# Query block of a transformer stack: two root chains, two sets of normalised tiles, and the opening of the cross-attention moved into it

## The edit

The query block takes its statistics, root and refinement in two halves of eight tiles each, the first half ahead of the second half's statistics, and has two sets of normalised tiles that chunks use in turn. The identity matrix is loaded between the second and third chunk of x. These parts of the cross-attention block are now in the query block: the first two context loads (SP), the zeroed and constant tiles (GpSimd), the high parts of the weights (ACT, before its second chunk), their rests (GpSimd instead of DVE, after the last normalised tile), the first two batches' context high parts (ACT, before its third chunk), their rests and the first batch's spread queries (GpSimd). In the cross-attention block the matmuls of the last key's values now follow the first key projection instead of standing first, and the DVE operation on them follows that batch's rests.

```diff
+def cross_attention_opening(m):
+
+    o = {"wks": m.sb("xa_wks", [P, 4, D], F32R), "wvs": m.sb("xa_wvs", [P, 4, D], F32R), "pad": m.sb("xa_pad", [P, 8]),
+         "ctx": m.sb("xa_ctx", [P, 2, 2, 2, S]), "cs": m.sb("xa_cs", [P, 2, 2, 2, SE], F32R),
+         "v": m.sb("xa_v", [P, 4, 2, G, 65]), "qbd": m.sb("xa_qbd", [P, 2, 2, G, P], F32R)}
+    for name in "eps_set rows_zeroed ones_ready pad_ready wh_ready wl_ready ch_pad_ready ch_ready cr_ready q_ready".split():
+        o[name] = m.sem("xa_" + name)
+    o["ctx_loaded"] = [m.sem(f"xa_ctx_loaded{i}") for i in range(2)]
+    return o
+
+
+def load_context(sp, io, o, i, slot):
+    sp.dma_start(o["ctx"][:, slot, 0, :, :], io["ctxT"][0:P, bass.ds(i * 2, 2), :]).then_inc(o["ctx_loaded"][slot], 16)
+    for r in (0, 64):
+        sp.dma_start(o["ctx"][r:r + 64, slot, 1, :, :],
+                     io["ctxT"][P:DC, bass.ds(i * 2, 2), :]).then_inc(o["ctx_loaded"][slot], 16)
+
+
+def spread_queries(pool, o, w, qs, b, par):
+    msk = w["c_mask8s"][:].unsqueeze(1).unsqueeze(3).to_broadcast([P, 2, 8, L])
+    for a in range(2):
+        src = qs[:, a, :, bass.ds(b * L, L)].unsqueeze(2).to_broadcast([P, 2, 8, L])
+        dst = o["qbd"][:, par, a].rearrange("p (h j) (e q) -> p h (j e) q", h=2, q=L)
+        pool.tensor_tensor(dst, src, msk, ALU.mult).then_inc(o["q_ready"], 1)
+
+
+def rest_of_context(pool, o, b, par, slot):
+    pool.wait_ge(o["ch_ready"], b * 2 + 2)
+    pool.tensor_tensor(o["cs"][:, par, 1, :, 0:S], o["ctx"][:, slot, :, par, :], o["cs"][:, par, 0, :, 0:S],
+                       ALU.subtract).then_inc(o["cr_ready"], 1)
+
+
+def query_phase(nc, io, xs, qs, finite, o, xw, csum, eps, load_early):
...
-        xn = p.sb("qa_xn", [P, 4, D])
+        xn = p.sb("qa_xn", [P, 2, 4, D])
...
+                if c == 1:
+                    sp.dma_start(ident[:], io["c_ident"]).then_inc(w_loaded, 16)
             sp.dma_start(wq[:], io["Wq"].rearrange("(k p) m -> p k m", p=P)).then_inc(w_loaded, 16)
             sp.dma_start(bq[:], io["bq"]).then_inc(w_loaded, 16)
-            sp.dma_start(ident[:], io["c_ident"]).then_inc(w_loaded, 16)
             load_early(sp)
+            load_context(sp, io, o, 0, 0)
+            load_context(sp, io, o, 1, 1)
+
+        @block.gpsimd
+        def _(pool):
+            for ws in (o["wks"], o["wvs"]):
+                pool.memset(ws[64:P, 3, :].bitcast(F32), 0.0).then_inc(o["rows_zeroed"], 1)
+            pool.wait_ge(o["rows_zeroed"], 2)
+            pool.memset(eps[:], EPS).then_inc(o["eps_set"], 1)
+            for i in range(4):
+                pool.memset(o["v"][:, i, :, :, 64], 1.0).then_inc(o["ones_ready"], 1)
+            pool.memset(o["pad"][:], 0.0).then_inc(o["pad_ready"], 1)
+            pool.wait_ge(xw.loaded, xw.total)
+            pool.wait_ge(xn_ready, T)
+            for n, (a, ws) in enumerate(((xw["Wk"], o["wks"]), (xw["Wv"], o["wvs"]))):
+                pool.wait_ge(o["wh_ready"], 3 * n + 2)
+                pool.tensor_tensor(ws[:, 1, :], a[:, 0, :], ws[:, 0, :], ALU.subtract).then_inc(o["wl_ready"], 1)
+                pool.wait_ge(o["wl_ready"], 2 * n + 1)
+                pool.tensor_tensor(ws[64:P, 2, :], a[64:P, 1, :], ws[64:P, 2, :], ALU.subtract).then_inc(o["wl_ready"], 1)
+                pool.wait_ge(o["wl_ready"], 2 * n + 2)
+            pool.wait_ge(q_stored, 2)
+            pool.wait_ge(rest_stored, 2)
+            spread_queries(pool, o, xw, qs, 0, 0)
+            for b in range(2):
+                rest_of_context(pool, o, b, b, 0)
 
         @block.vector
         def _(dve):
-            for t in range(T):
-                dve.wait_ge(x_loaded[t // 4], 16)
-                dve.bn_stats(stats[:, t, :], xs[:, t, :]).then_inc(step, 1)
-            for t in range(T):
-                dve.wait_ge(step, t + 1)
-                dve.bn_aggr(mv[:, t, :], stats[:, t, :]).then_inc(step, 1)
-            dve.wait_ge(step, 2 * T)
-            dve.tensor_scalar(ve[:], mv[:, :, 1], EPS, None, ALU.add).then_inc(var_ready, 1)
-            dve.wait_ge(sqrt_ready, 1)
-            rsqrt_refined(dve, rt[:], rs[:], tmp[:], step, 2 * T, ve[:])
+            HT = T // 2
+
+            def measure(c):
+                dve.wait_ge(x_loaded[c], 16)
+                for t in range(4 * c, 4 * c + 4):
+                    dve.bn_stats(stats[:, t, :], xs[:, t, :]).then_inc(stats_ready, 1)
+
+            def variances(h):
+                for t in range(HT * h, HT * h + HT):
+                    dve.wait_ge(stats_ready, t + 1)
+                    dve.bn_aggr(mv[:, t, :], stats[:, t, :]).then_inc(mv_ready, 1)
+                dve.wait_ge(mv_ready, HT * h + HT)
+                dve.tensor_scalar(ve[:, HT * h:HT * h + HT], mv[:, HT * h:HT * h + HT, 1], EPS, None, ALU.add).then_inc(var_ready, 1)
+
+            def scales(h):
+                g = slice(HT * h, HT * h + HT)
+                dve.wait_ge(sqrt_ready, h + 1)
+                rsqrt_refined(dve, rt[:, g], rs[:, g], tmp[:, g], step, 5 * h, ve[:, g])
 
             def rest(c):
                 for h in range(2):
@@ -159,32 +227,67 @@
                                              ).then_inc(rest_stored, 1)
 
             def normalise(c):
+                if c >= 2:
+                    dve.wait_ge(tp_ready, 2 * c - 2)
                 for j in range(4):
                     t = 4 * c + j
-                    if c:
-                        dve.wait_ge(tp_ready, 2 * c)
-                    dve.tensor_scalar(xn[:, j, :], xs[:, t, :], mv[:, t, 0:1], rs[:, t:t + 1],
+                    dve.tensor_scalar(xn[:, c % 2, j, :], xs[:, t, :], mv[:, t, 0:1], rs[:, t:t + 1],
                                       ALU.subtract, ALU.mult).then_inc(xn_ready, 1)
 
-            normalise(0)
-            for c in range(4):
-                if c < 3:
-                    normalise(c + 1)
+            def store_turned(c):
                 if c >= 2:
                     dve.wait_ge(qp_ready, 2 * c - 2)
                 for k in range(2):
                     dve.wait_ge(tp_ready, 2 * c + k + 1)
                     dve.tensor_copy(xnT[:, c % 2, k, :], tp[:, c % 2, k, :]).then_inc(xnT_ready, 1)
-                if c:
-                    rest(c - 1)
+
+            measure(0)
+            measure(1)
+            variances(0)
+            scales(0)
+            normalise(0)
+            normalise(1)
+            measure(2)
+            store_turned(0)
+            measure(3)
+            variances(1)
+            store_turned(1)
+            scales(1)
+            normalise(2)
+            rest(0)
+            normalise(3)
+            store_turned(2)
+            rest(1)
+            store_turned(3)
+            rest(2)
             rest(3)
 
         @block.scalar
         def _(act):
-            act.wait_ge(var_ready, 1)
-            act.activation(rt[:], ve[:], ACT.Sqrt).then_inc(sqrt_ready, 1)
+            def root(h):
+                g = slice(T // 2 * h, T // 2 * h + T // 2)
+                act.wait_ge(var_ready, h + 1)
+                act.activation(rt[:, g], ve[:, g], ACT.Sqrt).then_inc(sqrt_ready, 1)
+
+            root(0)
+            root(1)
             act.wait_ge(w_loaded, 48)
             for c in range(4):
+                if c == 1:
+                    act.wait_ge(xw.loaded, xw.total)
+                    for a, ws in ((xw["Wk"], o["wks"]), (xw["Wv"], o["wvs"])):
+                        for k in range(2):
+                            act.activation(ws[:, 2 * k, :], a[:, k, :], ACT.Copy).then_inc(o["wh_ready"], 1)
+                        act.activation(ws[0:64, 3, :], a[0:64, 1, :], ACT.Copy).then_inc(o["wh_ready"], 1)
+                if c == 2:
+                    act.wait_ge(o["pad_ready"], 1)
+                    act.activation(o["cs"][:, :, :, :, S].rearrange("p a b c -> p (a b c)"), o["pad"][:], ACT.Copy
+                                   ).then_inc(o["ch_pad_ready"], 1)
+                    act.wait_ge(o["ctx_loaded"][0], 48)
+                    for b in range(2):
+                        for k in range(2):
+                            act.activation(o["cs"][:, b, 0, k, 0:S], o["ctx"][:, 0, k, b, :], ACT.Copy,
+                                           accum_out=csum[:, k, b:b + 1]).then_inc(o["ch_ready"], 1)
...
-                        mm = pe.transpose(tp[:, c % 2, k, P * j:P * j + P], xn[:, j, P * k:P * k + P], ident[:])
+                        mm = pe.transpose(tp[:, c % 2, k, P * j:P * j + P], xn[:, c % 2, j, P * k:P * k + P], ident[:])
...
         @block.sync
...
-            load(0, 0)
-            load(1, 1)
             sp.wait_ge(vl_ready, 1)
...
         @block.tensor
-            pe.matmul(ptp[0:B, 0:D], cl[:, 0, :], wv[:, 0, :], start=True, stop=False)
-            pe.matmul(ptp[0:B, 0:D], cl[0:64, 1, :], wv[0:64, 1, :], start=False, stop=True).then_inc(vlp_ready, 1)
...
             project_k(0, 0)
+            pe.matmul(ptp[0:B, 0:D], cl[:, 0, :], wv[:, 0, :], start=True, stop=False)
```

(70 more changed lines are left out.)

## The program it belongs to

```python
x = x + _L0_xattn_ref(_layernorm(x, axis=-1), ctx_768, Wq, bq, Wk, bk, Wv, bv, Wo, bo)

def _layernorm(x, axis=-1, eps=1e-05):
    m = jnp.mean(x, axis=axis, keepdims=True)
    v = jnp.var(x, axis=axis, keepdims=True)
    return (x - m) / jnp.sqrt(v + eps)

def _L0_xattn_ref(query, key_value, Wq, bq, Wk, bk, Wv, bv, Wo, bo):
    NUM_HEADS = 16
    CLAMP = 10000.0
    B, Nq, Cq = query.shape
    Nkv = key_value.shape[1]
    H = NUM_HEADS
    D = Cq // H
    scale = D ** (-0.5)
    q = (query @ Wq + bq).reshape(B, Nq, H, D).transpose(0, 2, 1, 3)
    k = (key_value @ Wk + bk).reshape(B, Nkv, H, D).transpose(0, 2, 1, 3)
    v = (key_value @ Wv + bv).reshape(B, Nkv, H, D).transpose(0, 2, 1, 3)
    attn = jnp.einsum('bhqd,bhkd->bhqk', q, k) * scale
    attn = jnp.clip(attn, -CLAMP, CLAMP)
    attn = jax.nn.softmax(attn, axis=-1)
    ...
    x = jnp.einsum('bhqk,bhkd->bqhd', attn, v).reshape(B, Nq, Cq)
    return x @ Wo + bo
```

## Where the time went without the edit

| | |
|---|---|
| median of 3 runs | 1226.8 us |
| lowest, highest | 1224.36, 1227.06 us |
| profiled execution: its own time, its span | 1225.03 us, 1223.3 us |
| mean granted TensorE clock over the span | 0.944 |
| busy, share of the span: PE, PEld | 88%, 80% |
| DVE, ACT, POOL | 64%, 53%, 65% |

### One profiled run, no edit

How to read it: one execution, slowest core, us unless ns; L and a number is a source line. 1 busy time by engine, 2 the same in 40 slices (tenths; PEclk the granted TensorE clock), 3 DMA queues, 4 the chain that set the end, 5 groups by cost and what they waited for, 6 DMA issues and landing times. The chain is left out here.

```text
span 1223.3 us, 27556 instructions
## 1 busy us (share of the span) xinstructions
PE 1081.9 (88%) x8144; PEld 973.9 (80%) x8145; DVE 783.1 (64%) x2337; ACT 649.1 (53%) x1499; POOL 801.1 (65%) x835
## 2 busy tenths in 40 slices
PE   4799999999999999879889954899999833999998
PEld 2599999999999999768667743688888622899897
DVE  5566666666666666565456558976776556664663
ACT  1565655655556565153367755766666442553451
POOL 0487777777777778224578750677777503789895
PEclk9899999999999999789899986899999965999999
DMA  4212111111221211089000032133333247645520
GB/s 115 78 53 70 56 56 52 53 54 52 62 63 52 68 57 46 28 214 371 7 1 0 0 59 83 34 53 52 52 52 52 39 143 226 191 119 113 156 45 10
DMA packets 72147, 94.27 MB, mean 77 GB/s; under 512 B 14828, under 2 KB 52160, under 8 KB 72096
## 3 DMA queue, kind: packets, MB, share of 16 engines
q1 hardware_dynamic: 53584, 73.00, 18.7%
q0 software_dynamic: 16032, 20.62, 10.5%
q10 hardware_dynamic: 2480, 0.03, 0.1%
HBM read 73.69 MB, written 22.18 MB: 78 GB/s over the span
## 5 line engine op out<-in xcount | busy, mean ns | idle before, releaser
L1860 POOL DMA_INDIRECT e_x<-rows,source x71 | 76.1, 1071 | 102.1 <-DMA rows<-weight 40.3
L428 PE MATMUL xa_ob<-xa_v,xa_pT 128*128 128x65 f32 x1024 | 135.1, 276 | 0.2 <-DVE xa_pT L653 0.2
L495 POOL TENSOR_TENSOR xa_qbd<-qs,xw_c_mask8s 128x512 fp32r<-128x512 f32 x128 | 131.8, 1051 | 2.3 <-ACT xa_pr L583 2.2
L566 ACT ACTIVATE xa_kT<-xa_kvp,xw_bk 128x258 fp32r<-128x258 f32 x128 | 61.2, 478 | 131.5 <-PE xa_kvp L382 123.9
L583 ACT ACTIVATE xa_pr<-xa_pr,xa_nm 128x257 f32<-128x257 f32 x256 | 109.6, 500 | 34.4 <-DVE xa_nm L649 34.3
L428 PEld LDWEIGHTS xa_ob<-xa_v,xa_pT 128*128 128x128 f32 x1024 | 126.5, 194 | 0.3 <-DVE xa_pT L653 0.3
L642 DVE TENSOR_SCALAR_CACHE_REDUCE xa_pr<-xa_sc 128x257 f32<-128x257 f32 x256 | 98.1, 421 | 23.4 <-PE xa_sc L408 23.4
L525 POOL TENSOR_TENSOR xa_ol<-xa_om,xa_tl 128x256 f32<-128x256 f32 x64 | 47.1, 736 | 81.7 <-DVE xa_rinv L670 81.5
L1865 POOL DMA_INDIRECT base<-e_y,place x39 | 71.6, 1837 | 36.4 <-DVE e_y L2148 19.5
L2527 PE MATMUL e_hb<-e_xTs,e_w1s 128*128 128x512 f32 x384 | 90.9, 396 | 1.9 <-issue 1.9
L653 DVE TENSOR_SCALAR xa_pT<-xa_ptp 128x512 f32<-128x512 f32 x128 | 87.7, 685 | 7.2 <-PE xa_ptp L417 3.2
(11 more groups left out here) (360 smaller groups left out, 3289.9 us busy)
## 6 DMA issues: line engine op xcount, KB each, us to landing
e_w<-in_F_W SPq DMA_DIRECT2D x16, 1024.0 KB, 8.0
w<-in_W SPq DMA_DIRECT2D x24, 512.0 KB, 8.7
xa_ctx<-in_ctxT SPq DMA_DIRECT2D x32, 257.0 KB, 3.0
xa_ctx<-in_ctxT SPq DMA_DIRECT2D x64, 128.5 KB, 3.1
xa_vb<-vlx SPq DMA_DIRECT2D x64, 128.0 KB
rows<-xs_oT SPq DMA_DIRECT2D x8, 512.0 KB, 4.4
xs_oT<-in_x SPq DMA_DIRECT2D x4, 512.0 KB, 5.8
base<-xs_oT SPq DMA_DIRECT2D x4, 512.0 KB, 3.4
```

The costliest lines, as they stand in the source:

```text
L428: mm = pe.matmul(ob[:, 65 * g:65 * g + 65], pT[:, par, g, t, :], v[:, vs, t, g, :], start=(g == 0 and t == 0), stop=(g == G - 1 and t == 1 ...
L495: pool.tensor_tensor(dst, src, msk, ALU.mult).then_inc(q_ready, 1)
L1860: return pool.indirect_dma_start(out=out, out_offset=None, in_=rows, in_offset=bass.IndirectOffsetOnAxis(ap=index, axis=0))
```

## Timing with the edit

Run time went down by 1.1%.

The changed kernel took 1212.92 us (median of 4 executions, 1206.89 to 1215.3) against 1226.93 us of the kernel before (median of 4, 1224.36 to 1227.8): 14.0 us less. The ratio is 0.9889 with a 95% interval of 0.9865 to 0.9913, that is 10.7 to 16.6 us of 1226.9. The profiled execution took 1215.3 us, the longest of the four, with a span of 1213.5 us at a mean granted clock of 0.944; the two profiled spans are thus only 9.8 us apart. The busy shares hardly move: PE 89%, PEld 80%, DVE 64%, ACT 53%, POOL 66%.

What follows compares the result with a forecast made beforehand. Bound by one dependent chain at the start, then TensorE. 12 us for the earlier first key matmul, up to 1 more if the clock holds, 1 off for last-key values: 12 us less, 1215 us, range 1209 to 1222.

Steps and rivals of the forecast that it cites:

- The query block: Kernel's first block: transposes start at 11.5 to 12 us, matmuls end near 34, block ends near 35.5, about 5 us less.
- the term: End of the query block: two root chains let it end near 35.5 us, about 5 us less.
- The gap between the blocks: Query block to cross-attention: first key matmul follows at once, near 36 us instead of 48, 12 us less.
- The clock: TensorE at the first key matmul: up to 1 us more gained if its granted clock does not fall.
- The last key's values: Cross-attention's first steps: HBM trip ends about 8 us later against them; GpSimd just meets it or waits; 1 us off.
- The sum: Whole kernel: 12 us less, 1215 us, since TensorE stays full after its beginning.
- the start: First key matmul of the cross-attention: near 36 us instead of 48, 12 us less.
- the way back: Early cross-attention: 1 us taken off the gain for GpSimd possibly waiting on late last-key values.

Runs made afterwards that it cites:

- the chains alone: Kernel before with only two root chains, two sets of normalised tiles, DVE's new order and the earlier identity load; 1218.50 us, ratio 0.9946.
- the opening alone: Changed kernel with one root chain, one set of normalised tiles, DVE's old order and the late identity load put back; 1220.92 us, ratio 0.9958.

## Afterwards

### Why the prediction was right

**What made the kernel faster.** It starts the cross-attention's matmuls 13.1 us earlier (34.89 instead of 48.02 us), by two parts that add: the root chains with the second set of tiles and DVE's new order end the query block 6.2 us earlier, and the opening made inside it shortens the gap from block end to first key matmul from 7.78 to 0.88 us. With the chains alone the kernel took 1218.5 us, with the opening alone 1220.9, with both 1212.9, against 1225.3 to 1226.9 before. Neither is hidden behind the other, and the work behind does not take the gain up: with the chains alone the third batch's values were stored 6.14 us earlier than before, and the last batch's still 6.14 us earlier (481.03 against 487.17 us). From 200 to 400 us TensorE is busy for 200.00 of 200 us, before and after.

**The query block.** The prediction let the first transposes start at 11.5 to 12 us, as soon as eight tiles' statistics allow, and the block end near 35.5, 5 us less. They started at 10.88 us, when a load ended, and the block ended at 34.01, 6.2 us less: the term was 1.2 us too small. The earlier start does not explain this. With the chains alone the transposes started at 11.94 us, 1.06 us later, and the block still ended at 34.13. What sets its end are the third chunk's tiles, for which TensorE waits 1.57 us: it gets them at 20.25 us, 6.26 us earlier than before, and all behind them takes as long as before. The prediction's sum was this start, 18 us of matmuls and about 4 us of waits for DVE; it did not see that one of these waits sets the end, for both of these starts. That the halved chain would free these transposes early was right.

**The gap between the blocks.** It put the first key matmul near 36 us, 12 us earlier. It ran at 34.89, 13.1 us earlier, straight behind the block's end, since the context's parts and the first batch's spread queries were done under the query block's matmuls.

**The clock.** The prediction allowed up to 1 us more if the clock did not fall. It fell: TensorE idled for 2.39 us between the blocks, and about 1 us into the work behind that, matmuls went from 0.28 to 0.42 us at 35.9 us and stayed there until 42.6, the lower of the two clocks, 1.2 GHz instead of 2.4. The Trainium skill, page "TensorE: Matmul & The Clock Gate", section "What's actually happening", says that the array falls to 1.2 GHz when idle and is released to 2.4 GHz by activity. The two levels agree with the trace, whose granted clock averages 0.59 in this stretch; but the fall itself came while TensorE was busy. With two unused matmuls that left only 0.93 us of idle time, the clock stayed full and the third batch was 2.9 us earlier, so a clock that does not fall is worth 2.9 us and not up to 1.

**The last key's values: the step that failed.** The prediction took off 1 us because GpSimd would wait for these values, which are read back from HBM later. GpSimd did not wait: its first operation on them follows the one before it as closely as in the kernel before. What was given back, 2.4 us by the third batch, went to TensorE: the first batch took 8.25 us to the second's key matmuls instead of 5.87. The last key's matmuls now stand in its path, and the lower clock covers most of the batch. With the clock kept full the same batch took 5.24 us, though these matmuls were still in it, and they held up what follows by 0.3 us; by estimate about 2.1 of the 2.4 us are the longer stay at the lower clock. So 2.4 us stood where the sum had 1, for another reason.

**The sum.** Forecast were 12 us less and 1215 us. With a clock that falls, its own terms make 11 (12 for the start, 1 back), and the trace shows 10.73 by the third batch: the start was 1.1 us better and the way back 1.4 us worse, so that they agree is partly luck. By the executions the gain is 14.0 us (interval 10.7 to 16.6). The traced pair does not show all of that: its spans differ by 9.8 us, as the profiled execution of the changed kernel was its slowest; against ten other executions of the kernel before (1225.3 us) the gain is 12.4 us.

**What stays open.** From the third to the last batch the lead grows from 10.73 to 12.27 us: 61 steps take 6.930 us each instead of 6.955. The chains alone have the old step (481.03 less 56.76 us over 61), the opening alone the new (482.27 less 59.54). It belongs to the opening, then, but why a step is 0.025 us shorter was not tried. Behind the last batch, up to the span's end, the profiled execution of the changed kernel takes 2.5 us longer than that of the kernel before (738.6 against 736.1 us). The three other kernels with the opening take 737.5 to 738.3 us, the chains alone 735.7: in these single executions the longer end goes with the opening too, and about undoes the shorter steps. Neither was traced to a cause.

### What to carry to other kernels

Here, where the pipelined steps keep TensorE full, an earlier start arrived nearly whole at the last batch. Look at the start of the program, where a serial chain and a block boundary can leave TensorE idle for several microseconds that the busy share over the whole span does not show. Split a statistic over all tiles so that the first tiles go on while the last ones load, and prepare the next block's first operands on engines that idle in this one. Then look at the clock behind the remaining gap: here a 2.4 us idle time was followed by 6.7 us at half speed, and filling it down to 0.93 us brought the attention forward by 2.9 us in the trace, too little to be seen in a single execution's time. Compare with the clock of the kernel before in the same stretch, since that kernel may have lost time to it too, as here.

### What the runs showed of the hardware

After an idle time of 2.39 us TensorE's clock fell, and not at once: the first seven key matmuls still ran at the full clock, the fall came about 1 us into new work, and the lower clock lasted 6.7 us although TensorE was busy throughout. With the last key's matmuls left out it lasted 3.4 us behind the same idle time. A shorter idle time was followed by a fall as well: with the chains alone TensorE idled for 1.91 us between the blocks, the first row of the last key's matmuls took 0.62 us and the second 0.88 (granted clock 0.66 in it), where both take about 0.65 us at the full clock. An idle time of 0.93 us, with two unused matmuls ahead of it, brought no fall, nor did one of 1.57 us ahead of the third chunk's transposes in the query block. What else decides it was not tried. With those two unused matmuls, a row of 1.88 us, the attention moved up by 2.9 us. The last key's matmuls show the price of the clock by themselves: the same two rows took 1.11 us each at the lower clock and about 0.65 us at the full one.
